# Splitting the last Mish block, the Mish of the node output and two dense products of a four-layer graph network by halves

## The diff under test

Three places. (a) Mish of the last message block goes through ScalarE in two groups of two tiles, each with its own pair of table loads, and VectorE makes the low parts and the one-hots of the first two tiles before those of the last two. (b) Mish of the node output is split in the same manner, and the product with W4 first takes chunks k = 0, 1 for all three node tiles, after two Mish tiles, then k = 2, 3 after all four. (c) The second dense product of the fourth layer waits for weight chunks 0 and 1 only, does k = 0 to 3 for node tiles 0 and 1, then waits for chunks 2 and 3, ends those two tiles, and does the third whole. The number of TensorE passes is the same.

```diff
 ScalarE
-            for i in range(-2, NB):
+            for i in range(-2, NB - 1):
                 nc.scalar.preload_act_table_set("sigmoid_and_others")
                 mish_angles(z_and_m_tiles(i))
...
+            for half in range(2):
+                nc.scalar.preload_act_table_set("sigmoid_and_others")
+                mish_angles(m_tiles(NB - 1)[2 * half:2 * half + 2])
+                if half:
+                    for s in range(2):
+                        message_high(NB - 1, s)
+                nc.scalar.preload_act_table_set("trig_and_small")
+                for tile in m_tiles(NB - 1)[2 * half:2 * half + 2]:
+                    mish_weight(tile)
+            for s in range(2, SUB):
+                message_high(NB - 1, s)
             turn(yT)
-            nc.scalar.preload_act_table_set("sigmoid_and_others")
-            hidden_tiles = [("u", 0, s) for s in range(KT)]
-            mish_angles(hidden_tiles)
-            nc.scalar.preload_act_table_set("trig_and_small")
-            for tile in hidden_tiles:
-                mish_weight(tile)
+            for half in range(2):
+                hidden_tiles = [("u", 0, s) for s in range(2 * half, 2 * half + 2)]
+                nc.scalar.preload_act_table_set("sigmoid_and_others")
+                mish_angles(hidden_tiles)
+                nc.scalar.preload_act_table_set("trig_and_small")
+                for tile in hidden_tiles:
+                    mish_weight(tile)
 VectorE (the loop now ends at NB - 1; its last block written out)
...
+            mish_out(("m", NB - 1, 0))
+            mish_out(("m", NB - 1, 1))
+            mish_input(("m", NB - 1, SUB - 1))
+            for half in range(2):
+                if half:
+                    mish_out(("m", NB - 1, 2))
+                    mish_out(("m", NB - 1, 3))
+                for s in range(2 * half, 2 * half + 2):
+                    message_low(NB - 1, s)
+                for s in range(2 * half, 2 * half + 2):
+                    message_onehot(NB - 1, s)
...
-            for m in range(KT):
+            for m in range(3):
                 mish_input(("u", 0, m))
-            for m in range(KT):
+            for m in range(2):
+                mish_out(("u", 0, m))
+            mish_input(("u", 0, 3))
+            for m in range(2, KT):
                 mish_out(("u", 0, m))
 TensorE
-            pe.wait_ge(mish_r, 2 * ET + KT)
-            for t in range(NT):
-                product(bank[4 + t][:, :], lambda k: tile(hidT, k, t), lambda k: weight(("w4",), k), KT, node_g)
+            for half in range(2):
+                pe.wait_ge(mish_r, 2 * ET + 2 * half + 2)
+                for t in range(NT):
+                    for k in range(2 * half, 2 * half + 2):
+                        last = pe.matmul(bank[4 + t][:, :], tile(hidT, k, t), weight(("w4",), k), start=(k == 0), stop=(k == KT - 1),
+                                         skip_group_check=True)
+                    if half:
+                        last.then_inc(node_g, 1)
...
-            for c in range(4):
-                arrived("wf2", c)
+
+            def second3(t, half):
+
+                for k in range(4 * half, 4 * half + 4):
+                    last = pe.matmul(bank[4 + t][:, :], tile(hidT, k, t), weight(("wf2",), k), start=(k == 0), stop=(k == 7),
+                                     skip_group_check=True)
+                if half:
+                    last.then_inc(node_g, 1)
+
+            arrived("wf2", 0)
+            arrived("wf2", 1)
+            pe.wait_ge(gelu_r, 4)
+            for t in range(2):
+                second3(t, 0)
+            arrived("wf2", 2)
+            arrived("wf2", 3)
             pe.wait_ge(gelu_r, 8)
-            for t in range(NT):
-                product(bank[4 + t][:, :], lambda k: tile(hidT, k, t), lambda k: weight(("wf2",), k), 8, node_g)
+            for t in range(2):
+                second3(t, 1)
+            for half in range(2):
+                second3(2, half)
```

More of the change, by code:

```diff
@@ L1462, in _ @@
                 add_attr(1, s)
-            for i in range(NB + 1):
-                z_in, z_out, m_now = i + 2 < NB, i + 1 < NB, i < NB
+            for i in range(NB - 1):
+                z_in = i + 2 < NB
                 for s in range(SUB):
-                    if m_now:
-                        take_turned(i, s)
+                    take_turned(i, s)
                 if z_in:
@@ L1473, in _ @@
                 for s in range(SUB):
-                    if z_out:
-                        mish_out(("z", i + 1, s))
+                    mish_out(("z", i + 1, s))
                     if s >= 1:
-                        if m_now:
-                            mish_input(("m", i, s - 1))
+                        mish_input(("m", i, s - 1))
                         if z_in:
@@ L1482, in _ @@
                         message_onehot(i - 1, s)
-                if m_now:
-                    mish_input(("m", i, SUB - 1))
+                mish_input(("m", i, SUB - 1))
                 if i == 0:
@@ L1488, in _ @@
                     attr_low(i + 5)
-                if m_now:
-                    for s in range(SUB):
-                        mish_out(("m", i, s))
+                for s in range(SUB):
+                    mish_out(("m", i, s))
+            for s in range(SUB):
+                take_turned(NB - 1, s)
+            for s in range(SUB):
+                message_low(NB - 2, s)
+            for s in range(SUB):
+                if s >= 1:
+                    mish_input(("m", NB - 1, s - 1))
+                message_onehot(NB - 2, s)
+            mish_out(("m", NB - 1, 0))
[9 more added lines that the diff above has]
+                    message_onehot(NB - 1, s)
             for t in range(NT):
```

## What the kernel has to compute

```python
def _L1_gnn_ref(x, edge_index, edge_attr, W1, b1, W2, b2, W3, b3, W4, b4, gamma, beta):
    def mish(x):
        return x * jnp.tanh(jax.nn.softplus(x))
    edge_feat = jnp.concatenate([x[src], x[dst], edge_attr], axis=-1)
    h = mish(edge_feat @ W1 + b1)
    messages = mish(h @ W2 + b2)
    agg = jax.ops.segment_sum(messages, dst, num_segments=x.shape[0])
    u = mish(jnp.concatenate([x, agg], axis=-1) @ W3 + b3)
    out = u @ W4 + b4
    ...
def _L3_gnn_ref(...):
    ...
    ffn = jax.nn.gelu(x1 @ W_ffn1 + b_ffn1, approximate=False) @ W_ffn2 + b_ffn2
    ...
```

## Where the time went without the edit

| | |
|---|---|
| median of 3 runs | 1713.12 us (1709.01 to 1720.79) |
| the profiled execution's own time | 1720.29 us |
| its span | 1718.4 us |
| TensorE busy | 1502.1 us (87%) |
| VectorE, ScalarE, GpSimd busy | 848.4, 582.7, 414.8 us |
| mean granted TensorE clock | 0.944 of full |
| TensorE in the chain that ended last | 58% |

### Profiler output for the unedited kernel

How to read it: one execution, slowest core, us unless ns; L and a number is a source line. 1 busy time by engine, 2 the same in 40 slices (tenths; PEclk the granted TensorE clock), 3 DMA queues, 4 the chain that set the end, 5 groups by cost and what they waited for, 6 DMA issues and landing times.

```text
span 1718.4 us, 18366 instructions
## 1 busy us (share of the span) xinstructions
PE 1502.1 (87%) x6053; PEld 909.8 (53%) x6054; DVE 848.4 (49%) x1776; ACT 582.7 (34%) x1260; POOL 414.8 (24%) x354
## 2 busy tenths in 40 slices
PE   6999789969899998869999997588876999898999
PEld 3455445747676665435555554355444654674444
DVE  2487664852212113246776653877485422771442
ACT  1155441601111011257777752444062210431000
POOL 1467773000000000552544200233100000740100
PEclk9999999969999999879999998899977999999999
DMA  9897774314666433753544200223001244640122
GB/s 326 317 339 233 219 239 150 122 31 156 212 224 215 147 126 104 189 125 62 111 96 113 50 0 25 92 74 128 0 0 37 74 171 164 209 117 25 49 75 91
DMA packets 117801, 225.06 MB, mean 131 GB/s; under 512 B 13392, under 2 KB 56016, under 8 KB 116960
## 3 DMA queue, kind: packets, MB, share of 16 engines
q1 hardware_dynamic: 78192, 117.03, 20.1%
q0 software_dynamic: 29952, 88.30, 18.6%
q10 hardware_dynamic: 9584, 18.79, 3.2%
HBM read 205.79 MB, written 18.28 MB: 130 GB/s over the span
## 4 chain that ended last, share of the span: by engine, by line
PE 58%; DVE 17%; issue 10%; DMA 6%; POOL 5%; ACT 4%; SPq 0%; DVEq 0%; ACTq 0%; POOLq 0%
PE bank L1794 19%; PE bank L2048 8%; PE bank L2351 5%; PE bank L2061 4%; PE bank L2308 4%; PE bank L1952 3%; PE bank L1846 2%; POOL edge_rows L634 2%; PE bank L2082 2%; DVE work L1439 1%; DVE stats L1059 1%; PE bank L1894 1%; DMA edge_rows<-edge_destination_rows,dstc 1%; DMA edge_rows<-pair_logits_odd 1%; PE bank L1943 1%
## 5 line engine op out<-in xcount | busy, mean ns | idle before, releaser
L615 POOL TENSOR_TENSOR rstd<-varp,half 128x1 f32<-128x1 f32 x36 | 29.0, 805 | 794.9 <-DVE varp L1061 794.9
L1794 PE MATMUL bank<-wring,hold 128*128 128x512 f32 x384 | 176.8, 608 | 16.9 <-DVE hold L1409 16.9
L1794 PE MATMUL bank<-wring,xT 128*128 128x512 f32 x288 | 128.6, 606 | 7.0 <-DMA wring<-in_L_gnn_Ww 3.6
L1794 PEld LDWEIGHTS bank<-wring,hold 128*128 128x128 f32 x384 | 73.7, 195 | 99.6 <-issue 75.8
L1354 DVE SCALAR_TENSOR_TENSOR big<-bank,b1e,big 128x128 f32<-128x128 f32 (+1 forms) x64 | 24.5, 383 | 154.7 <-ACT big L821 154.7
L767 ACT ACTIVATE leak<-bank 128x512 f32<-128x512 f32 x96 | 52.1, 595 | 142.5 <-PE bank L1943 142.5
L1794 PEld LDWEIGHTS bank<-wring,xT 128*128 128x128 f32 x288 | 55.7, 195 | 76.8 <-issue 72.8
L1952 PE MATMUL bank<-leak,wsel 128*8 128x256 f32 x384 | 94.5, 403 | 0.4 <-DVE logit L1133 0.4
L1767 PE MATMUL bank<-iota,zeros 128*128 128x384 f32 x262 | 88.0, 495 | 0.0
L2351 PE MATMUL bank<-wring,xT 128*128 128x512 f32 x192 | 87.6, 603 | 0.0
L669 POOL DMA_INDIRECT ring<-message_destination_rows,dstc x48 | 80.7, 1680 | 15.7 <-issue 14.3
(11 more groups left out here) (343 smaller groups left out, 3175.8 us busy)
## 6 DMA issues: line engine op xcount, KB each, us to landing
wring<-in_L_ffn_W SPq DMA_DIRECT2D x64, 512.0 KB, 4.8
more<-in_L_ffn_W SPq DMA_DIRECT2D x48, 512.0 KB, 5.8
wring<-in_L_ffn_experts SPq DMA_DIRECT2D x16, 512.0 KB, 4.4
wring<-in_L_gnn_W SPq DMA_DIRECT2D x12, 512.0 KB, 5.4
pair_logits<-leak ACTq DMA_DIRECT2D x3, 1536.0 KB, 12.0
pair_logits_odd<-leak ACTq DMA_DIRECT2D x3, 1536.0 KB, 14.3
big<-pair_logits SPq DMA_DIRECT2D x3, 1536.0 KB, 6.4
edge_rows<-pair_logits_odd SPq DMA_DIRECT2D x3, 1536.0 KB, 9.9
```

The source lines that it names most:

```text
L1794: last = pe.matmul(out, lhs(k), rhs(k), start=(k == 0), stop=(k == n - 1))
```

## Forecast, written ahead of the run

TensorE was taken to bound all three places, idling behind waits, then running at the lower clock. Terms 6.7 + 7.9 + 8.5 = 23.1 us gave 1690 us; 1 us for handovers made 1691, range 1685 to 1699.

## Timing with the edit

The edit saved 0.91% of the run time.

| | before | after |
|---|---|---|
| median | 1717.15 us (9 runs, 1709.01 to 1721.29) | 1700.11 us (9 runs, 1696.32 to 1705.55) |
| ratio | 1 | 0.9909 (95% interval 0.9888 to 0.9930) |
| span of the profiled execution | 1718.4 us | 1698.3 us |
| mean granted TensorE clock in it | 0.944 | 0.948 |

A forecast was written before the change was run, and what follows sets the result against it.

The forecast's parts named there:

- its three terms: Gains at the last message block, the node output and the fourth layer's dense product: 6.7 + 7.9 + 8.5 = 23.1 us.
- Last message block (the last 512 edges), its Mish by halves: Last aggregate: TensorE goes straight on with tiles 0 and 1; stage ends near 1034 instead of 1040.7, gaining 6.7 us.
- Node output, its Mish and the W4 product by halves: Output: half of W4's passes, 5.2 us, run while ScalarE ends tiles 2 and 3; gain 8.1, less VectorE's 0.2: 7.9 us.
- Fourth layer, its second dense product by halves of the weight: Fourth layer: first two chunks' passes fill the 5.3 us wait, and 48 passes at full clock save 3.2: 8.5 us.
- what follows each place starts from its end, so it should come through: Stages behind the three places: they start from each place's end, so the summed 23.1 us should reach the total, 1690 us.
- the 8.2 us that the prediction put down to the clock: Clock part of the three terms, slow passes after TensorE's idle stretches: 2.8 + 2.2 + 3.2 us.
- both added pairs of table loads end up on the path: Strongest way to slower: loads cost 5.1 us, waits stay, no fourth-layer gain: 1718 us; chance of slower 0.02.
- one place gives half: Called more likely than the way to slower: one of the three places gives half; no chance of its own.

## Looking back

### Why the prediction was wrong, though its three terms were right

The forecast was 1691 us (1685 to 1699), a fall of 22.1 us from the median known then; measured was 1700.11 us, a ratio of 0.9909, 15.6 us. Of the 9.1 us between forecast and median, 4.0 us are the level of the kernel before, which came out higher with more runs, and about 5 us are gain that didn't come through. With either of the two alone the time would have lain inside the range.

The main cause: the three changed places gave what was forecast, 22.9 us in the traces, but about 5 us of it were given back in the third layer, in which nothing was changed, by a lower granted clock of TensorE. From the last addition to the W4 product to the fourth layer's second dense product the kernel before took 494.9 and 495.6 us in two executions, at a mean granted clock of 0.93; the changed kernel took 500.2 and 500.8 us, at 0.91, with equal work on every engine. In the traces' clock records that layer has 72 us at the lower level before and 89 us after. With the fourth layer's part of the change alone it had 75 us of them and took 495.7 us. When dummy products (extra products whose result nothing reads) kept TensorE busy in the waits of that layer alone, the changed kernel fell from 0.9905 to 0.9866 of the time of the kernel before (500.8 to 493.9 us in that stretch), while the kernel before hardly gained by the same filling (0.9990; 495 to 492.3 us). With the clock so evened out at 0.95 in both, the change was worth 21.3 us by the ratios (about 16 to 27) and 19.8 us by the medians, near the forecast of 22.1. Set against the 15.6 us without the filling that difference is not clear of noise, but in the traces the third layers then differed by 1.6 us instead of 5.

The mean clocks of all executions say the same without any trace. The three places had 20 us at the lower level before and none after, which alone should raise the mean clock by about 0.006 (an estimate: half of 20 us, of 1715, as the lower level, 1.2 GHz, is half of 2.4). It fell instead: 0.9483 over 42 executions of the kernel before, 0.9464 over 14 of the changed one. So on average the low clock came back somewhere else; that this was mainly the third layer is shown by two executions of the changed kernel, both at its median.

Point by point:

- **Last message block (the last 512 edges), its Mish by halves: forecast 6.7 us, measured 6.5.** From the last bias addition to the end of the last aggregate the kernel took 18.1 us before and 11.5 after. The forecast that two tiles would be ready before TensorE ran out of passes was off by 0.3 us of idle time, not enough for the clock to fall (1.00 in that stretch).
- **Node output, its Mish and the W4 product by halves: forecast 7.9 us, measured 7.9.** 33.2 us became 25.3. The forecast left 0.2 us of it to VectorE, which adds to the product; its last addition starts 0.1 us later behind the product than before. The added table loads took 1.28 us each and did not hold up TensorE, whose 24 passes had no gap, though the last Mish tile came with nothing to spare. The Trainium skill, "ScalarE: Activation LUTs", section "What ACT_TABLE_LOAD costs", gives about 1283 ns for the load, which this trace confirms, and about 1380 ns of draining beside it, which it does not: the load began 0.02 us after the last result of the function before, and the next function 0.01 us after the load (1022.91 + 1.28, then 1024.20).
- **Fourth layer, its second dense product by halves of the weight: forecast 8.5 us, measured 8.5.** With this part alone the kernel took 0.9962 of the time before, 6.5 us (3.3 to 9.8), and the product 21.2 us without a wait. The old product is not the same in every execution: it took 29.3 us in two traces and about 28.2 in two others, at a clock of 0.88 and 0.94, so the term is about 7 to 8.5 us.
- **The step that failed: "what follows each place starts from its end, so it should come through".** It took the clock of the stages behind as fixed, and priced only the low clock that the change takes away. The runs showed a third layer that took 5.2 us more, at 0.91 instead of 0.93. With dummy products in the three waits of the kernel before, all waits kept, the clock rose to 1.00 there and the stretches shortened by 7.5 us, close to the 8.2 us that the prediction put down to the clock; yet in that execution, the slowest of 10, the third layer took 500.7 us, and the kernel as a whole gained 5.3 us (1.2 to 9.4).
- **The level it started from.** The median of three runs known then, 1713.12 us, was 1717.15 us with six more, and 1714.77 and 1714.02 us in later sets. This moves the expected time by 1 to 4 us upwards, and the time missed the range by 1.1 us, so the range was also too narrow for a baseline of three runs that lay 12 us apart.
- **The rivals it named.** That both added pairs of table loads end up on the path, or that one place gives half, did not happen.

The spread itself goes mostly with the clock (correlation -0.85): over 24 executions of the kernel before on one chip the time went from 1720.5 us at a mean granted clock of 0.944 to 1706.8 us at 0.954. The Trainium skill, "TensorE: Matmul & The Clock Gate", section "What's actually happening", says that the ramp to full speed is "run-variable", since it depends on where the work lies against the hardware's own free-running observation; these runs agree in that the fourth layer's old product ran at 0.88 in two executions and at 0.94 in two others.

What stays open is why the changed kernel meets the less favourable clock pattern, and in how many executions. It is no law of the new second layer: with that part alone the profiled execution, the fastest of eight, had a third layer of 491.7 us with 68 us at the lower level, the shortest of those without dummy products in it, and with the old second layer, its waits filled, one had 500.7, the slowest of ten. That the low stretches depend on how the third layer's waits happen to lie in time, which every change ahead of them shifts, fits with all traces but was not tested by itself. The rival, that the traces of the kernel before had overstated its losses in the three places, explains 1.5 us by the traces at hand: with only the third layer filled, in an execution at the median, the three places, still in their old code, took 79.1 us, against 80.6. No trace of the unfilled kernel before at its median exists, so this is no upper bound; the two that were taken are 6 us above it, and half of that, 3 us, lies ahead of the change.

### What to carry to other kernels

Price a removed wait twice, as idle time and as the slow passes behind it, but do not book the second part as certain: the clock may fall elsewhere by as much. Before summing, list the later stages in which TensorE waits for a few microseconds at a time at a granted clock of 0.7 to 0.8; they can take back part of a gain made ahead of them. Try dummy products in those waits: here they brought the changed kernel 6.7 us by the ratios, and the kernel before 1.7 us, which may be none. Take the clock of each execution beside its time before believing a level from three runs.

### What the runs showed of the hardware that was not expected

- In stages behind a change the granted clock can move although their code and load are the same: 0.93 and 0.91 over 500 us, worth 5 us. In the traces the third layer took 491.7 us with 68 us at the lower level, 494.9 to 495.7 with 72 to 75, and 500.2 to 500.8 with 89.
- The loss is less than the clock suggests: 0.010 of mean clock, 0.954 against 0.944, went with 13.7 us of 1720, 0.8%, and the 17 us more at the lower level in the third layer with 5. TensorE is busy for 87% of the span and has 58% of the chain that ended last.
- Dummy products in the waits cost no time here: in the changed kernel's third layer they raised TensorE's busy time from 427.2 to 440.8 us while the stretch shrank from 500.2 to 493.9 us.
